# Rows written from each group's own gathers, and x transposed out of the first operand plane

**Trace summary.** How to read it: one execution, slowest core, us unless ns; L and a number is a source line. 1 busy time by engine, 2 the same in 40 slices (tenths; PEclk the granted TensorE clock), 3 DMA queues, 4 the chain that set the end, 5 groups by cost and what they waited for, 6 DMA issues and landing times.

```text
span 520.0 us, 7082 instructions
## 1 busy us (share of the span) xinstructions
PE 418.3 (80%) x2304; PEld 223.2 (43%) x2304; DVE 291.2 (56%) x454; ACT 286.9 (55%) x915; POOL 316.8 (61%) x324
## 2 busy tenths in 40 slices
PE   0005293589797499799999998989999999999967
PEld 0001031234343155355555454545555656565546
DVE  3306516276674785667775756676667575666000
ACT  0002053438387277466676775766777566666652
POOL 4777777777777777777777777777777720000000
PEclk9999676879799699799999999999999999999989
DMA  8364754888876887888878868887788688850000
GB/s 234 73 172 115 207 143 120 221 237 218 220 232 177 244 262 189 232 242 232 257 214 229 237 196 224 245 242 242 204 217 257 172 252 250 230 183 1 1 1 0
DMA packets 41387, 99.12 MB, mean 191 GB/s; under 512 B 9979, under 2 KB 15589, under 8 KB 41222
## 3 DMA queue, kind: packets, MB, share of 16 engines
q1 hardware_dynamic: 29458, 89.85, 59.0%
q0 software_dynamic: 10240, 5.26, 6.8%
q10 hardware_dynamic: 1652, 3.56, 2.6%
HBM read 90.77 MB, written 7.87 MB: 190 GB/s over the span
## 4 chain that ended last, share of the span: by engine, by line
POOL 45%; PE 31%; issue 14%; DMA 5%; ACT 2%; SPq 1%; DVE 0%; ACTq 0%
POOL gath L177 45%; PE bank_H L361 14%; PE bank_C L361 10%; PE bank_G L361 5%; DMA xh<-xs_d 3%; DMA gath<-in_table,ids_sb 1%; PE bank_T L368 1%; ACT gq L260 1%; SPq L209 1%; PE bank_X L376 1%; DMA base_sb<-in_base 1%; ACT pq L260 1%; ACT top L260 0%; SPq L195 0%; SPq L199 0%
## 5 line engine op out<-in xcount | busy, mean ns | idle before, releaser
L237 DVE TENSOR_TENSOR z<-op 117x512 f32<-117x512 f32 x448 | 280.9, 695 | 179.9 <-DMA op<-xs_d 122.3
L177 POOL DMA_INDIRECT gath<-in_table,ids_sb x320 | 316.6, 989 | 102.2 <-issue 97.2
L361 PE MATMUL bank_H<-z,w1s 117*64 117x512 f32 x896 | 228.9, 642 | 0.0
L260 ACT ACTIVATE pq<-bank_G 64x240 f32<-64x240 f32 (+1 forms) x192 | 64.5, 336 | 68.2 <-PE bank_G L361 62.2
L361 PEld LDWEIGHTS bank_H<-z,w1s 117*64 117x64 f32 x896 | 59.1, 144 | 98.0 <-issue 77.0
L376 PE MATMUL bank_X<-ident_f,xh 78*128 78x78 f32 x128 | 16.8, 260 | 92.2 <-DMA xh<-xs_d 92.2
L361 PEld LDWEIGHTS bank_G<-xblk,hx 128*103 128x103 f32 x512 | 67.2, 168 | 52.5 <-issue 46.2
L361 PE MATMUL bank_G<-xblk,hx 128*103 128x156 f32 x512 | 83.6, 306 | 1.6 <-ACT gq L260 0.9
L260 ACT ACTIVATE gq<-bank_G 39x156 f32<-39x156 f32 (+5 forms) x288 | 80.3, 279 | 3.3
L260 ACT ACTIVATE xblk<-bank_X 32x156 f32<-32x156 f32 x256 | 74.3, 290 | 2.2
L260 ACT ACTIVATE hx<-bank_X 128x156 f32<-128x156 f32 x64 | 19.3, 302 | 80.6 <-PE bank_X L376 77.6
(11 more groups left out here) (19 smaller groups left out, 66.0 us busy)
## 6 DMA issues: line engine op xcount, KB each, us to landing
op<-xs_d SPq DMA_DIRECT2D x160, 468.0 KB
gath<-in_table,ids_sb POOLq DMA_INDIRECT x320
xh<-xs_d SPq DMA_DIRECT2D x32, 156.0 KB
xs_d<-gath SPq DMA_DIRECT2D x48, 80.0 KB
xs_d<-gath SPq DMA_DIRECT2D x56, 40.0 KB
w2f<-in_w ACTq DMA_DIRECT2D x1, 1280.0 KB, 9.7
wt_sb<-in_wt ACTq DMA_DIRECT2D x1, 512.0 KB, 11.6
xs_d<-gath SPq DMA_DIRECT2D x8, 64.0 KB
```

The lines of the kernel that those rows point to most:

```text
L177: pool.indirect_dma_start(out=gath[:, b % NG, j, :], out_offset=None, in_=table, in_offset=bass.IndirectOffsetOnAxis(ap=ids_sb[:, j, b:b + ...
L237: nc.vector.tensor_tensor(z[:, n, cols], op[:, k % NO, a, cols], op[:, k % NO, b, cols], ALU.mult).then_inc(s_z, 1)
L260: return nc.scalar.activation(dst, src, ACT.Copy)
L361: return nc.tensor.matmul(dst, lhsT, rhs, start=first, stop=last)
```

**Old kernel.**

| what | value |
|---|---|
| time, median of 3 runs (lowest to highest) | 521.97 us (521.21 to 523.91) |
| the profiled execution: its time, its span | 521.81 us, 520.0 us |
| TensorE matmul busy | 418.3 us (80%) |
| VectorE busy | 291.2 us (56%) |
| ScalarE busy | 286.9 us (55%) |
| GpSimd busy | 316.8 us (61%) |
| mean granted clock of TensorE | 0.941 of full speed |
| moved by DMA | 99.12 MB, 191 GB/s on average |
| longest wait of SyncE's queue | 207.9 us, for gathers to land |

**Task.**

```python
e = stack([tbl_f[ids[:, f]] for f in range(39)], axis=1)      # 1024 x 39 x 32
def cin_layer(h0, h, W):                                      # W as F0 x Fi x K
    return einsum('bid,bjd,ijk->bkd', h0, h, W)
conv1 = cin_layer(e, e, W1)                                   # 128 maps
hidden1, final1 = conv1[:, :64], conv1[:, 64:]
conv2 = cin_layer(e, hidden1, W2)                             # 128 maps
z = concatenate([final1, conv2], axis=1).sum(axis=2)
h = relu(concatenate([z, dense_ctx], axis=1) @ W_top1 + b_top1)
h = relu(h @ W_top2 + b_top2)
y = h @ W_top3
```

**Patch.** Each group now has ten gathers of its own. In one gather a quarter of the partitions holds one field, each partition one sample, and four fields are fetched; the write to `xs_d` places 32 values (128 bytes) at a time, in three transfers, the last two for the rows that are written twice. SyncE waits for a group's gathers, writes them, waits for the writes, and loads the five planes. The load of `xh` is gone: TensorE transposes the 117 rows of the first plane, in two halves of four transposes, the first after the group's first product and the second after the transposes of the hidden maps; ScalarE copies every third column of the result. The base of each table is added from a slot of the indices' own array.

```diff
-    RUN, NB = ids.shape[1:]
-    UNITS = G // RUN
-    RUNW = RUN * D
-    PADF = NB * P // (UNITS * NK)
+    NI = ids.shape[2]
     PL = len(SHIFTS)
-    XH = 2 * F
     HXW = HID + F
...
-    XROWS = TURN + F
+    AGAIN = -(-(TURN - 3) // 4)
+    XROWS = F + 4 * (AGAIN + 1)
 
...
+    GATHER, WRITE = 16 * NI, 16 * 3
...
             pool.wait_ge(s_idx, 1)
-            for b in range(NB):
-                if b >= NG:
-                    k = last_granule(b - NG)
-                    pool.wait_ge(s_x[k % NX], written(k))
-                for j in range(RUN):
+            for k in range(NK):
+                if k >= NG:
+                    pool.wait_ge(s_x[(k - NG) % NX], WRITE * ((k - NG) // NX + 1))
+                for i in range(NI):
                     pool.indirect_dma_start(
-                        out=gath[:, b % NG, j, :], out_offset=None, in_=table,
-                        in_offset=bass.IndirectOffsetOnAxis(ap=ids_sb[:, j, b:b + 1], axis=0)).then_inc(s_gath[b % NG], 16)
+                        out=gath[:, k % NG, i, :], out_offset=None, in_=table,
+                        in_offset=bass.IndirectOffsetOnAxis(ap=ids_sb[:, k, i:i + 1], axis=0)).then_inc(s_gath[k % NG], 16)
 
         @block.sync
         def _(sp):
             sp.dma_start(ids_sb[:, :, :], ids).then_inc(s_ids, 16)
-            sp.dma_start(base_sb[:, :], base).then_inc(s_ids, 16)
 
             def plane(k, first, step):
 
                 return bass.AP(xs_d.tensor, (k * XROWS + first) * COLS, [[COLS, F], [step * COLS, BLOCKS], [1, COLS]])
 
-            def write_units(b):
-                sp.wait_ge(s_gath[b % NG], 16 * RUN * (b // NG + 1))
-                for k, group, row0, row1, p in unit_runs(b):
-                    cols = slice(group * RUNW, (group + 1) * RUNW)
-                    units = gath[:, b % NG, :, :].rearrange("p j d -> p (j d)")
-                    sp.dma_start(xs_d[k, row0:row1, cols], units[p:p + row1 - row0, :]).then_inc(s_x[k % NX], 16)
-                    again0, again1 = rewritten(row0, row1)
-                    if again0 < again1:
-                        p += again0 - row0
-                        sp.dma_start(xs_d[k, F + again0:F + again1, cols], units[p:p + again1 - again0, :]).then_inc(s_x[k % NX], 16)
-
             for k in range(NK):
-                for b in range(batches_ahead(k - 1), batches_ahead(k)):
-                    write_units(b)
-
-                sp.wait_ge(s_x[k % NX], written(k))
+                rows = xs_d[k, 0:4 * NI, :].rearrange("(i q) (s d) -> (q s) i d", q=4, d=D)
+                more = xs_d[k, F:F + 4 * (AGAIN + 1), :].rearrange("(i q) (s d) -> (q s) i d", q=4, d=D)
+                sp.wait_ge(s_gath[k % NG], GATHER * (k // NG + 1))
+                sp.dma_start(rows, gath[:, k % NG, :, :]).then_inc(s_x[k % NX], 16)
+                sp.dma_start(more[G:P, 0, :], gath[G:P, k % NG, 0, :]).then_inc(s_x[k % NX], 16)
+                sp.dma_start(more[:, 1:1 + AGAIN, :], gath[:, k % NG, 1:1 + AGAIN, :]).then_inc(s_x[k % NX], 16)
+
+                sp.wait_ge(s_x[k % NX], WRITE * (k // NX + 1))
                 if k >= NO:
                     sp.wait_ge(s_z, 2 * NP * (k - NO + 1))
+                    sp.wait_ge(s_xt, 2 * (k - NO + 1))
                 for n, (first, step) in enumerate(SHIFTS):
                     sp.dma_start(op[:, k % NO, n, :], plane(k, first, step)).then_inc(s_op[k % NO][n], 16)
-                if k >= NO:
-                    sp.wait_ge(s_xt, k - NO + 1)
-                sp.dma_start(xh[:, k % NO, :], xs_d[k, 0:F, :].rearrange("f (h c) -> f h c", h=2)).then_inc(s_xh[k % NO], 16)
 
...
-            def place_x(k):
-                act.wait_ge(s_xt, k + 1)
+            def place_x(k, h):
+                act.wait_ge(s_xt, 2 * k + h + 1)
                 if k == 0:
                     act.wait_ge(s_clear, 1)
                 if k >= 2:
                     act.wait_ge(s_pg, NF * (k - 1))
-                src = bank_X[:, 0:TH * XH].rearrange("p (t f h) -> p t f h", t=TH, h=2)
-                for h in range(2):
-                    tiles = slice(h * TH, (h + 1) * TH)
-                    copy(hx[:, k % 2, tiles, HID:HXW], src[:, :, :, h])
-                    for g in range(G4):
-                        part = slice(g * D, (g + 1) * D)
-                        last = copy(xblk[part, k % 2, tiles, g, :], src[part, :, :, h])
+                src = bank_X[:, 0:TH * ROWS].rearrange("p (t f b) -> p t f b", t=TH, b=BLOCKS)
+                tiles = slice(h * TH, (h + 1) * TH)
+                copy(hx[:, k % 2, tiles, HID:HXW], src[:, :, :, 0])
+                for g in range(G4):
+                    part = slice(g * D, (g + 1) * D)
+                    last = copy(xblk[part, k % 2, tiles, g, :], src[part, :, :, 0])
                 last.then_inc(s_xc, 1)
 
...
                 if k < NK:
-                    place_x(k)
+                    place_x(k, 0)
                 if k > 0:
                     copy_hiddenT(k - 1)
+                if k < NK:
+                    place_x(k, 1)
+                if k > 0:
                     copy_pg(k - 1)
...
-            def transpose_x(k):
-                pe.wait_ge(s_xh[k % NO], 16 * (k // NO + 1))
-                if k > 0:
-                    pe.wait_ge(s_xc, k)
+            def transpose_x(k, h):
+                pe.wait_ge(s_op[k % NO][0], 16 * (k // NO + 1))
+                if k > 0 or h > 0:
+                    pe.wait_ge(s_xc, 2 * k + h)
                 for t in range(TH):
-                    last = nc.tensor.transpose(bank_X[:, t * XH:(t + 1) * XH], xh[:, k % NO, t * P:(t + 1) * P], ident_f[0:XH, 0:XH])
+                    col = h * HALF + t * P
+                    last = nc.tensor.transpose(bank_X[:, t * ROWS:(t + 1) * ROWS], op[:, k % NO, 0, col:col + P], ident_f[0:ROWS, 0:ROWS])
                 last.then_inc(s_xt, 1)
 
             def gram(k, j):
                 t0, t1 = FILLS[j]
                 if j == 0:
                     pe.wait_ge(s_hT, k + 1)
-                    pe.wait_ge(s_xc, k + 1)
+                    pe.wait_ge(s_xc, 2 * (k + 1))
...
                 if k < NK:
-                    transpose_x(k)
                     if k == 0:
                         pe.wait_ge(s_const, 1)
-                    main(k, (0, 1, 2))
+                    main(k, (0,))
+                    transpose_x(k, 0)
+                    main(k, (1, 2))
                 if k > 0:
                     transpose_hidden(k - 1)
                 if k < NK:
+                    transpose_x(k, 1)
                     main(k, (3, 4))
...
-    field_of = np.arange(padded_fields) % fields
-    idx = ids[:, field_of].reshape(batch // run, run, padded_fields).transpose(0, 2, 1).reshape(-1, lanes, run).transpose(1, 2, 0)
-    base = np.tile(starts[field_of], batch // run).reshape(-1, lanes).T
+    field_of = [f % fields for f in range(groups * quads)]
+    idx = ids[:, field_of].reshape(batch // granule, granule, groups, quads).transpose(3, 1, 0, 2)
+    base = np.repeat(starts[field_of].reshape(groups, quads).T[:, None, None, :], granule, axis=1)
+    idx = np.concatenate([idx, base.astype(idx.dtype)], axis=2)
```

More of the change, by code:

```diff
@@ L1, in build @@
-def build(nc, ctxT, ids, base, table, w1a, w1b, ident, w2, w1fa, w1fb, wt1c, wt1f, bt1, wt2, bt2, wt3, out):
+def build(nc, ctxT, ids, table, w1a, w1b, ident, w2, w1fa, w1fb, wt1c, wt1f, bt1, wt2, bt2, wt3, out):
     from contextlib import ExitStack
@@ L52, in build @@
     NG, NX, NO = 4, 4, 2
[L54 to L77, removed]
-    for b in range(NB):
-        for k, _, row0, row1, _ in unit_runs(b):
-            again0, again1 = rewritten(row0, row1)
-            WRITES[k] += 1 + (again0 < again1)
-    def written(k):
-        return 16 * sum(WRITES[k % NX:k + 1:NX])
+    GATHER, WRITE = 16 * NI, 16 * 3
     xs_d = nc.dram_tensor("xs_d", (NK, XROWS, COLS), FP32, kind="Internal").ap()
@@ L97, in sem @@
             return ctx.enter_context(nc.semaphore(name))
-        ids_sb = sb("ids_sb", [P, RUN, NB], I32)
-        base_sb = sb("base_sb", [P, NB], I32)
+        ids_sb = sb("ids_sb", [P, NK + 1, NI], I32)
         ident_f = sb("ident_f", [P, P])
@@ L112, in build @@
         bt2_sb = sb("bt2_sb", [P, MC2])
-        gath = sb("gath", [P, NG, RUN, D])
+        gath = sb("gath", [P, NG, NI, D])
         op = sb("op", [ROWS, NO, PL, COLS])
-        xh = sb("xh", [XH, NO, HALF])
         z = sb("z", [ROWS, NP, COLS])
@@ L149, in build @@
         s_op = [[sem(f"s_op{n}_{i}") for i in range(PL)] for n in range(NO)]
-        s_xh = [sem(f"s_xh{n}") for n in range(NO)]
         s_z = sem("s_z")
@@ L219, in _ @@
         def _(dve):
-            dve.wait_ge(s_ids, 32)
-            nc.vector.tensor_tensor(ids_sb[:, :, :], ids_sb[:, :, :], base_sb[:, :].unsqueeze(1).to_broadcast([P, RUN, NB]),
+            dve.wait_ge(s_ids, 16)
+            nc.vector.tensor_tensor(ids_sb[:, 0:NK, :], ids_sb[:, 0:NK, :], ids_sb[:, NK:NK + 1, :].to_broadcast([P, NK, NI]),
                                     ALU.add).then_inc(s_idx, 1)
```

(16 more changed lines are left out.)

**After the run.** Run time went up by 6.3%.

The changed kernel takes 557.03 us (median; 552.16 to 563.43), the one before 522.82 us beside it: a ratio of 1.0626, 95% interval 1.0548 to 1.0704. It is slower by 6%. The profiled execution has a span of 555.2 us.

What follows compares the result with a forecast made beforehand. The transfer queue was to bind: 11.5 us loads + 1.8 pieces + 2 round trip = 15.3 us a group; 37 + 31 x 15.3 = 511, end near 547 us. Predicted 545 us, range 498 to 590, 0.66 slower.

Steps and rivals of the forecast that it cites:

- The cycle: SyncE's transfer queue, per group: loads 12.3 x 15/16 = 11.5, plus 1.8 and 2, giving 15.3 us.
- The short pieces: Scratch write in 2,016 pieces of 128 bytes, 14 ns each: at least 1.7 us a group, perhaps twice; 1.8 counted.
- The round trip: SyncE's wait for its write to land before issuing loads: 2 us a group counted as exposed.
- The start: Group 0 begins after 10 gathers instead of 16, about 7.9 us earlier; TensorE starts it near 37 us.
- TensorE's additional 0.9 us: TensorE, per group: eight transposes of 117 columns for four of 78, some 0.9 us more; alone hidden by gathers.
- The sum: TensorE's last group starts at 37 + 31 x 15.3 = 511 us, end near 547 us; 545 us predicted.
- the missing load: SyncE's queue: one load of sixteen per group dropped, so loads take 12.3 x 15/16 = 11.5 us.

**Why the prediction was right, and which of its terms were off.**

The kernel became slower because a group's write to the scratch is now issued behind the loads of the group before, and SyncE waits for it to land before it sends the next loads. With only the writes moved one group ahead, and the same 128-byte pieces and transposes, the kernel takes 510.5 us instead of 557.0 us, and the wait for writes falls from 157.6 to 2.1 us.

- **The cycle.** I forecast that the queue would set the pace at 15.3 us a group: 11.5 us of loads, 1.8 us of pieces, 2 us of exposed round trip. The loads of groups 2 and 29 are 15.46 us a group apart, and 13.04 us with the writes one group ahead, where the gathers pace them. So at least 2.4 us a group were lost to the order, where I had counted 2, and the loads and pieces together, 13.3 us in my sum, fit into 13.04 us. Two small errors cancel: that 15.3 lies so near to 15.46 is in part luck.
- **The short pieces.** I took the writes' 1.8 us from the gathers' 14 ns for a piece of 128 bytes. With the same bytes in long pieces (352 pieces a group instead of 2,016) the cycle shortened by 0.93 us, and the queue's busy time gives 10 ns per piece saved. These are the surplus of short pieces over long ones; no run shows the time of the whole write by itself. With the long pieces alone the kernel took 532.1 us, 24.9 us less and about half of what moving the writes ahead gave back. That below 512 bytes a transfer loses the line rate is what the Trainium skill, page "DMA: Bandwidth & Descriptors", section "Specifications", says; the trace agrees in direction with its 10 ns per short piece. With the writes ahead the same pieces stay within the gathers' pace.
- **The round trip.** I counted 2 us as exposed. With long pieces 14.53 us remain, 1.5 us over the gathers' pace. In the changed kernel's cycle from 101.52 us, SyncE waits for the write from 111.88 to 117.74 us, and the transfer engines' share, 0.9 until then, falls to 0.35 in the last 1.94 us of it: the size that I had counted. For the first group, whose write has no loads of planes ahead of it, 2.05 us pass from the end of the write's issue (21.39 us) to the first load (23.44 us):

```profile
20.96 0.43 SPq L156 DMA_DIRECT2D xs_d<-gath  x1
23.44 4.48 SPq L163 DMA_DIRECT2D op<-xs_d  x5
```

  The same page of the Trainium skill, section "Anatomy of one DMA — SWDGE (gpsimd) path", gives about 2 us of fixed cost per transfer, most of it the receipt of the last byte. That section is about GpSimd's transfers; the 2.05 us of this SyncE write are of that size, but they hold the movement of its last bytes too (the transfer engines are 0.70 busy meanwhile, with other transfers among them), so they do not test it.
- **The start.** I forecast TensorE's first group near 37 us, 7.9 us earlier than before; it started at 33.07 us, 12.4 us earlier. The first loads went out 6.2 us earlier (23.44 us against 29.69), and TensorE no longer begins with x, which was loaded behind all five planes, but with VectorE's first product, which needs two planes.
- **TensorE's additional 0.9 us.** I took it as hidden. It is, as long as the queue sets the pace. In the last five intervals between groups TensorE is the limit (busy 77.3 of 78.5 us), and a group takes (517.08 - 438.55) / 5 = 15.7 us. In the kernel before, the same five intervals, between these lines, take 14.9 us each:

```profile
409.42 2.79 PE L361 MATMUL bank_H<-z,w1s 117*64 117x512 f32 x12
...
483.85 2.80 PE L361 MATMUL bank_H<-z,w1s 117*64 117x512 f32 x12
```

  From the start of group 26 to the end the change loses some 6 us.
- **The sum.** It gave an end at 547 us, and I stated 545; the profiled execution ended at 555.2 us (557.0 us by the median time). The start came 4 us earlier than in the sum, the 31 intervals between TensorE's groups took 15.61 us each instead of 15.3 and added 10 us, and 38.1 us followed the last start instead of 36.
- **What the change is worth in its parts.** The group's own gathers and short pieces with x still loaded and the writes ahead took 523.9 us, no different from before (ratio 1.0031, 0.9990 to 1.0073). Dropping the load of x took that to 510.5 us. Putting the writes in line took it to 557.0 us. I had named the missing load as a sixteenth of the loads, 0.8 us; it is worth 0.9 us of the queue's cycle, 13 us with the writes ahead and 21.6 us with them in line (578.6 us with the load put back alone).

What stays open: how the 1.5 us that remain with long pieces divide between the write's receipt and the start of the next loads. No run separates the two.

**What to carry to other kernels.**

Where a write is read back through DRAM, try to issue it a full stage ahead of its reader, even when the data is ready no earlier: in one queue, "write, wait, load" emptied the queue once per stage here, for at least 2.4 us of 15.5. A lower busy share of the queue beside a longer span (56.1% against 59.0%, 555.2 us against 520.0) was the mark of it. When a small load is traded for work on another engine, look at which of the two paces the stage: here dropping 156 KB of load a group was worth more than the four additional transposes cost, as long as the queue set the pace.

**What the runs showed of the hardware that was not expected.**

The time that SyncE spends on issuing a transfer depends on what stands in the queue ahead of it. The columns are minimum, median and maximum ns. First the changed kernel: the write of 1,280 pieces, and the write of 96 pieces (12 KB) right behind it.

```profile
L154 SPq DMA_DIRECT2D xs_d<-gath x32: 374/647/1336, 19.8 to 492.5; - x32
L155 SPq DMA_DIRECT2D xs_d<-gath x32: 629/4124/6472, 20.3 to 493.2; - x32
```

Then the same two writes with the first in 128 long pieces; the second has its 96 pieces as before:

```profile
L155 SPq DMA_DIRECT2D xs_d<-gath x32: 324/596/987, 19.5 to 461.0; - x32
L156 SPq DMA_DIRECT2D xs_d<-gath x32: 420/466/1069, 19.9 to 461.7; - x32
```

The small write is issued in 0.65 us in the first group, with no loads of planes ahead; behind five loads and 1,280 pieces it takes 4.1 us in the median, and behind five loads and 128 pieces 0.47 us. So the time falls on a transfer of 12 KB that does not cause it. The chain of waits of the changed kernel gives 17.5% of the span to this small write, yet with long pieces its issue shrinks to 0.47 us and the wait for the write rises from 157.6 to 229.4 us: most of that issue time was waiting for the transfers ahead, and was no cost of its own.

The granted clock of TensorE fell with its gaps, but not with all of them. These are first products of groups in the changed kernel, with the wait before them in brackets:

```profile
48.54 1.98 PE L314 MATMUL bank_H<-z,w1s 117*64 117x512 f32 x4 [5.68 <-DVE z L188]
...
110.98 1.98 PE L314 MATMUL bank_H<-z,w1s 117*64 117x512 f32 x4 [3.76 <-DVE z L188]
...
421.41 1.08 PE L314 MATMUL bank_H<-z,w1s 117*64 117x512 f32 x4 [3.10 <-DVE z L188]
```

After waits of 5.68 and 3.76 us these four products took 1.98 us, with a granted clock of 0.50 (the lower of its two levels, 1.2 GHz) from 111.88 to 115.80 us; after a wait of 3.10 us they took 1.08 us, as they do without one. This is not what made the kernel slower: between its first write and its last loads SyncE waited for gathers and writes alone, never for TensorE or VectorE, and from 438.55 to 517.08 us, where TensorE was the limit, its granted clock was 1.00.
